# Half-width splitting of the first tile of rows, an earlier third weighing, and a later GpSimd rounding of the second expert's last weights

## The diff under test

The first tile's centring, turning and splitting are done in two halves of 256 columns, the second half through another PSUM bank, and the filling transposes after it (`WARM[3]`) are gone. In batches 1 and 2, DVE weighs the third block before `join_first` and `split_low_last`, and ACT computes its Gelu before it joins words of row tile 1. GpSimd's rounding waits for the third weighing (count FC = 3) and not for the second.

```diff
-    WARM = (30, 30, 4, 5)
+    WARM = (30, 30, 4)
+    HALF = D // 2
...
-                wait_primed(pool, a2_ready, 2 * FC * b + 2)
+                wait_primed(pool, a2_ready, 2 * FC * b + FC)
                 pool.tensor_copy(part_of(w_hi[1], 2, 1), part_of(w_raw[1], 2, 1)).then_inc(w2_rounded, 1)
...
+            def centre_first():
+
+                for place, signal in ((slice(0, HALF), half_centred), (slice(HALF, D), h_ready)):
+                    dve.tensor_scalar(h[:, place], ring_row(0, place.start, HALF), mv1[:, 0:1], None, ALU.subtract).then_inc(signal, 1)
+
+            def first_low():
+
+                lo = hT_lo[:, :, :].rearrange("p k t -> p (k t)")
+                hi = hT_hi[:, :, :].rearrange("p k t -> p (k t)").bitcast(FP32)
+                dve.wait_ge(half_high, 1)
+                dve.tensor_tensor(lo[:, 0:HALF], hT_ps[:, 0:HALF], hi[:, 0:HALF], ALU.subtract).then_inc(half_low, 1)
+                dve.wait_ge(hT_hi_done, 1)
+                dve.tensor_tensor(lo[:, HALF:D], z_ps[:, HALF:D], hi[:, HALF:D], ALU.subtract).then_inc(hT_lo_done, 1)
...
             rows_statistics(0)
-            centre(0)
+            centre_first()
             rows_statistics(1)
             ctx_low(8)
-            h_low(0)
+            first_low()
             centre(1)
...
                 split_low(b, 1, 1)
+                weigh(b, 0, 2)
                 if joined_ahead:
                     join_first(b + 1)
                     split_low_last(b)
-                weigh(b, 0, 2)
-                if joined_ahead:
                     split_low(b, 1, 2)
...
-            h_high(0)
+            high = hT_hi[:, :, :].rearrange("p k t -> p (k t)")
+            sc.wait_ge(half_turned, 1)
+            sc.activation(high[:, 0:HALF], hT_ps[:, 0:HALF], ACT.Copy).then_inc(half_high, 1)
+            sc.wait_ge(hT_done, 1)
+            sc.activation(high[:, HALF:D], z_ps[:, HALF:D], ACT.Copy).then_inc(hT_hi_done, 1)
...
                 split_high(b, 1, 2)
-                if joined_ahead:
-                    join_words(b + 1, [1])
                 at_least(sc, last_doubled, b)
                 gelu_of(b, 0, 2, chosen)
                 if joined_ahead:
-                    join_words(b + 1, [2, 3])
+                    join_words(b + 1, [1, 2, 3])
...
                 for k in range(KD):
+                    if halfway and k == KD // 2:
+                        halfway()
                     product(k, src_hi, ctx_hi, k == 0, False)
...
-            transpose_h(0)
-            warm_up(WARM[3], z_ps)
+            pe.wait_ge(half_centred, 1)
+            for k in range(KD // 2):
+                last = pe.transpose(hT_ps[:, k * P:(k + 1) * P], h[:, k * P:(k + 1) * P], ident[:, :])
+            last.then_inc(half_turned, 1)
+            pe.wait_ge(h_ready, 1)
+            for k in range(KD // 2, KD):
+                last = pe.transpose(z_ps[:, k * P:(k + 1) * P], h[:, k * P:(k + 1) * P], ident[:, :])
+            last.then_inc(hT_done, 1)
+            pe.wait_ge(half_high, 1)
             first_product(0, 0, lambda: transpose_h(1))
```

More of the change, by code:

```diff
@@ L342, in flamingo_kernel @@
         routed, tanh_done = sem("routed"), sem("tanh_done")
+        half_centred, half_turned, half_high, half_low = sem("half_centred"), sem("half_turned"), sem("half_high"), sem("half_low")
         gwT_done, gwT_copied = sem("gwT_done"), sem("gwT_copied")
@@ L1352, in expert_of, with expert_product @@
                 return j if j < E else pe.value_load(te_i[0:1, bass.ds(j - E, 1)], min_val=0, max_val=E - 1)
-            def expert_product(e, dst, src_hi, src_lo, lo_done, count, first_wait=None, middle=None, between=None):
+            def expert_product(e, dst, src_hi, src_lo, lo_done, count, first_wait=None, middle=None, between=None,
+                               halfway=None):
                 def product(k, src, weights, first, last):
@@ L1367, in expert_product @@
                     middle()
+                if halfway:
+                    pe.wait_ge(half_low, 1)
                 pe.wait_ge(lo_done, count)
@@ L1385, in low_context, with second_half @@
                     pe.wait_ge(ctx_lo_done, by_dve_until((j + 1) * KD))
-                pe.wait_ge(hT_hi_done, j + 1)
+                def second_half():
+                    pe.wait_ge(hT_hi_done, 1)
+                if j > 0:
+                    pe.wait_ge(hT_hi_done, j + 1)
                 at_least(pe, a_ready, j if j > 1 else 0)
@@ L1392, in first_product @@
                 expert_product(e, z_bank(j), hi, lo, hT_lo_done, j + 1, low_context if j < E else None,
-                               middle).then_inc(z_done, 1)
+                               middle, halfway=second_half if j == 0 else None).then_inc(z_done, 1)
             def second_product(j, e, between=None):
```

## The computation

```python
tid = clip(token_ids, 0, VOCAB - 1); expert_ids = minimum(tid // (VOCAB // E), E - 1)
for e in range(E):                       # E = 4, ctx[e] is 512 x 512
    g = silu(einsum('bsd,fd->bsf', h, ctx[e])); u = einsum('bsd,fd->bsf', h, ctx[e])
    out = where(expert_ids == e, einsum('bsf,df->bsd', g * u, ctx[e]), out)
x = x + tanh(g_xattn[0]) * out           # h = layernorm(x)
...
gate_logits = einsum('bd,ed->be', h2.mean(axis=1), gate_W)   # h2 = layernorm(x)
topk_vals, topk_idx = top_k(softmax(gate_logits), 2); topk_vals /= topk_vals.sum()
h = gelu(einsum('bsd,bkdf->bksf', h2, W1[topk_idx]) + b1[topk_idx])
eo = einsum('bksf,bkfd->bksd', h, W2[topk_idx]) + b2[topk_idx]
x = x + tanh(g_ffn[0]) * einsum('bk,bksd->bsd', topk_vals, eo)
```

## Where the time went without the edit

| | |
|---|---|
| time before, median of 3 (lowest, highest) | 271.71 us (271.53, 271.77) |
| profiled execution: its time, its span | 271.93 us, 270.0 us |
| busy: PE, DVE, ACT, POOL | 98%, 78%, 54%, 42% of the span |
| granted TensorE clock, mean | 0.998 of full speed |
| PE waiting for DVE `gate_sums` (L923) | 0.6 us, 2 times |
| PE waiting for DVE `ctx_lo` (L987) | 0.5 us, 2 times |

### Its profile

How to read it: one execution, slowest core, us unless ns; L and a number is a source line. 1 busy time by engine, 2 the same in 40 slices (tenths; PEclk the granted TensorE clock), 3 DMA queues, 4 the chain that set the end, 5 groups by cost and what they waited for, 6 DMA issues and landing times.

```text
span 270.0 us, 4432 instructions
## 1 busy us (share of the span) xinstructions
PE 264.0 (98%) x1335; PEld 216.9 (80%) x1335; DVE 211.9 (78%) x456; ACT 146.7 (54%) x210; POOL 112.3 (42%) x172
## 2 busy tenths in 40 slices
PE   8999999999999999999999999999999999999995
PEld 8888888888888888888887878886788767888783
DVE  8799978898888899588779588889487884867164
ACT  4745332476777777774467043896284943444120
POOL 6585156557666566355540035320283211900010
PEclk9999999999999999999999999999999999999999
DMA  6880034256567956332973515997299605940004
GB/s 194 302 270 21 0 113 163 79 117 158 135 144 124 301 142 134 78 78 82 293 236 121 173 59 152 296 236 230 73 331 168 197 0 138 307 163 0 0 0 155
DMA packets 45282, 40.24 MB, mean 149 GB/s; under 512 B 25256, under 2 KB 33710, under 8 KB 45260
## 3 DMA queue, kind: packets, MB, share of 16 engines
q1 hardware_dynamic: 42048, 29.83, 41.0%
q0 software_dynamic: 3040, 9.98, 12.2%
q10 hardware_dynamic: 172, 0.15, 0.2%
HBM read 25.52 MB, written 9.19 MB: 129 GB/s over the span
## 4 chain that ended last, share of the span: by engine, by line
PE 79%; DVE 8%; DMA 4%; ACT 3%; issue 2%; SPq 1%; POOL 1%; DVEq 0%; ACTq 0%
PE bank L1357 39%; PE bank L1331 9%; PE bank L1333 9%; PE bank L1332 9%; PE bank L1348 3%; PE bank L1409 3%; DMA raw_ctx<-in_ctx 2%; DMA w_raw<-in_L_ffn_W 2%; DVE ctx_lo L904 1%; PE bank L1339 1%; PE bank L1512 1%; DVE w_hi L947 1%; PE bank L1545 1%; PE bank L1544 1%; DVE x_even L995 1%
## 5 line engine op out<-in xcount | busy, mean ns | idle before, releaser
L1331 PE MATMUL bank<-w_lo,ctx_hi 128*128 128x512 f32 x80 | 31.6, 395 | 0.5 <-DVE ctx_lo L987 0.5
L1333 PE MATMUL bank<-w_hi,ctx_lo 128*128 128x512 f32 x80 | 31.2, 390 | 0.0
L1332 PE MATMUL bank<-w_hi,ctx_hi 128*128 128x512 f32 x80 | 31.2, 390 | 0.0
L1211 ACT ACTIVATE act<-bank,tables 128x512 f32<-128x512 f32 x16 | 11.0, 686 | 33.0 <-PE bank L1333 33.0
L1087 ACT ACTIVATE aT_hi<-bank 128x512 fp32r<-128x512 f32 x18 | 10.8, 598 | 25.9 <-PE bank L1348 25.8
L1204 ACT ACTIVATE w_hi<-w_raw 128x512 fp32r<-128x512 f32 (+3 forms) x22 | 21.1, 977 | 6.5 <-DMA w_raw<-in_L_ffn_W 5.4
L1331 PE MATMUL bank<-ctx_lo,w_hi 128*128 128x512 f32 x60 | 23.6, 393 | 0.0
L1357 PE MATMUL bank<-ctx_hi,hT_hi 128*128 (+1 forms) x80 | 23.4, 415 | 0.1
L550 POOL DMA_INDIRECT x_scratch<-x_ring,put_rows x17 | 21.5, 1266 | 4.8 <-POOL x_ring L549 4.6
L549 POOL TENSOR_TENSOR x_ring<-x_ring,half 128x1 f32<-128x1 f32 x17 | 11.0, 648 | 29.9 <-DVE x_ring L766 29.9
L1332 PE MATMUL bank<-ctx_hi,w_hi 128*128 128x512 f32 x60 | 23.4, 390 | 0.0
(11 more groups left out here) (238 smaller groups left out, 660.7 us busy)
## 6 DMA issues: line engine op xcount, KB each, us to landing
raw_ctx<-in_ctx SPq DMA_DIRECT2D x4, 1024.0 KB, 7.7
w_raw<-in_L_ffn_W SPq DMA_DIRECT2D x8, 512.0 KB, 4.8
x_even<-x_scratch SPq DMA_DIRECT2D x8, 257.0 KB, 4.8
w_raw<-in_L_ffn_W SPq DMA_DIRECT2D x8, 256.0 KB, 4.0
w_raw<-in_L_ffn_W SPq DMA_DIRECT2D x4, 448.0 KB, 3.5
out<-x_even SPq DMA_DIRECT2D x7, 256.0 KB, 2.3
w_raw<-in_L_ffn_W SPq DMA_DIRECT2D x4, 384.0 KB, 6.1
x_odd<-x_scratch SPq DMA_DIRECT2D x4, 257.0 KB, 4.8
```

The source lines that it names most:

```text
L1211: sc.activation(act[:, c % 2, :], hid_ps[k % 2][:, :], ACT.Gelu, bias=b1_of(s, c, slice(0, P), chosen[s])).then_inc(gelu_done, 1)
L1331: pe.matmul(dst, s_hi, m_lo, start=first, stop=False)
L1332: pe.matmul(dst, s_hi, m_hi, start=False, stop=False)
L1333: return pe.matmul(dst, s_lo, m_hi, start=False, stop=last)
```

## Measured

The kernel now needs 0.51% more time.

| | before | after |
|---|---|---|
| time, median (lowest, highest), 7 runs each | 271.71 us (271.53, 273.5) | 272.8 us (272.54, 275.5) |
| ratio after to before, 95% interval | | 1.0051 (1.0033 to 1.0069) |
| profiled execution: time, span | 271.93 us, 270.0 us | 272.7 us, 270.7 us |
| PE waiting for the third weighing (`ctx_lo`) | 0.5 us, 2 times | none |
| PE waiting for the gate sums | 0.6 us, 2 times | 3.1 us, 2 times |

The kernel became slower, by 1.09 us in the medians. The profile shows one gain and one larger loss.

A forecast was written before the change was run, and what follows sets the result against it. The prediction took PE to bound the kernel nearly everywhere (98% busy), so only its few stalls matter. Its terms summed as 271.71 - 0.45 + 0.85 = 272.1 us, range 271.2 to 272.7 us.

The forecast's parts named there:

- both its terms: The first tile's gain of 0.45 us, and a loss of about 0.85 us over batches 1 and 2.
- First step: First tile: with halves PE starts its product near 17.22 and not 17.68; gain 0.45 us, kept.
- Second step: Batches 1 and 2: earlier weighing removes PE's stall of about 0.5 us, but PE only reaches the gate-sum stall sooner.
- Third step: Batches 1 and 2: with GpSimd's rounding after the third weighing, gate sums come 0.4 us later each, about 0.85 us lost.
- The way to the other side: Copies do not collide with the rounding, VectorE loses nothing, only the first tile's gain is left: 271.2 us; chance of faster 0.15.

## Looking back

### Why the prediction was wrong

The forecast was 272.1 us, a time within 0.2% as the likeliest case, with 272.7 us as the upper end. The measured time was 272.8 us against 271.71 us before, 0.5% slower. The signs of both its terms were right; one term was mis-sized, and that is where the error lies: the late rounding was to cost 0.85 us and cost 1.52 us (272.8 us against 271.28 us without it), while everything else in the change was to gain 0.45 us and gained 0.43 us (271.28 us against 271.71 us).

**The main cause of the measured outcome** is that GpSimd's rounding of the second expert's last weights now waits for the third weighing. DVE must have the rounded weights before it splits them, and the splits stand ahead of the gate sums that PE waits for. With GpSimd released by the second weighing again, and all else of the change kept, the kernel took 271.28 us and not 272.8 us, and PE waited 1.6 us and not 3.1 us for the gate sums.

**First step: tile 0 in halves gains 0.45 us.** It held but for one small point. ScalarE's half took 0.38 us (0.37 forecast) and PE started its product 0.46 us sooner. VectorE's later work was to fit just in time for tile 1, but tile 1's centring came too late by 0.10 us, so the trace keeps 0.36 us. The kernel with the halves alone took 271.11 us, 0.58 us under the kernel before.

**Second step: the earlier weighing removes one stall of PE and makes the next one longer, with no net gain.** It held: with halves and earlier weighing but the early rounding, the gate sums reached PE 9.39 and 9.40 us behind the third hidden block in batches 1 and 2, with the halves alone 9.40 us both times. The two kernels took 271.28 and 271.11 us, with intervals that overlap.

**Third step, the one that failed: the late rounding makes the gate sums 0.4 us later in each of two batches, 0.85 us together.** The mechanism was the one forecast, down to the second join copy that GpSimd holds; only its size was off. Counted from the third hidden block, PE's logits matmul, which needs the gate sums, came at 10.14 us in both batches. Before, it came at 9.52 us in batch 1 and 9.41 us in batch 2: 0.62 + 0.73 = 1.35 us in the two traces. With the early rounding put back it is 9.39 and 9.40 us, which makes 1.49 us, and the medians of that pair differ by 1.52 us. Three things made the term too small:
- The Gelu was taken to start almost with the end of the matmul: two Gelus of 0.68 us that end at 180.74 start at 179.38, 0.43 us behind the start of the last matmul (178.95). It started 178.97 - 178.36 = 0.61 us behind it: 0.18 us more on a path that had no slack any more.
- From the end of the weighing to the end of the first join copy, behind which the rounding gets free of DVE, the forecast left 0.30 us (182.06, and 183.7 less the 1.34 us of the rounding). It was 0.38 us: the weighing ended at 181.65, and the two copies, of 0.46 and 1.75 us, ended at 183.67, so the second began at 181.92 and the first ended at 182.03. The rest was sized right. The rounding ended 1.32 us behind the first copy (183.35), and the splits started 0.35 us behind the rounding (183.70), as forecast. All in all the splits started 5.34 us behind the last matmul and not 5.10 us, and the split of the last 1024 columns 6.65 us behind it and not 6.45 us, so that each batch lost 0.2 us more than the forecast 0.4 us.
- The cost was read in batch 1, whose 9.52 us was the slower of the two; batch 2 had 9.41 us, and the change brings both to the same 10.14 us. That is 0.11 us more. In batch 1 of the kernel before, DVE came to the split behind the second weighing 0.11 us later against PE: 0.11 us ahead of the last matmul (178.84 against 178.95), where it was 0.22 us in batch 2 (211.08 against 211.30). With the change that no longer counts, as DVE stands idle for the Gelu in both batches (0.61 and 0.62 us), and the path starts from PE.

**The way to the other side** (the copies do not collide with the rounding, nothing is lost, 271.2 us) did not come. With the copies moved out of the rounding's way the kernel still took 272.04 us, as DVE then idles 1.73 us for the rounding. That shows that the collision was not the whole cost (0.31 of 0.74 us per batch), and that without it the change would still not have gained.

On the collision, "SBUF — State Buffer" of the Trainium skill, section "SBUF: two separate sides", says that DVE and GpSimd share one port pair as an exclusive lock, which whoever starts first keeps for its whole instruction; of DVE's instructions it names those in a two-port mode, and those with two inputs in SBUF against a GpSimd instruction that reads SBUF. This case's rows agree: a 256-column subtraction of two SBUF inputs takes 0.42 us or 1.69 us, and a 16-bit copy 0.46 us or 1.76 us, by whether it falls behind GpSimd's rounding. In which mode the copy ran, no row shows.

What stays open: the trace of the halves alone places 0.36 us of its 0.58 us at tile 0; the rest is not placed and may be the spread of the runs.

### What to carry to other kernels

When an operation is moved so that it no longer holds another engine, ask who waits for its result: here 1.27 us of holding was removed on DVE, and the result came 0.74 us later where it was needed. A wait of PE that is removed is worth nothing when PE then only reaches the next wait sooner; what counts is when the last producer ahead of that next wait is done. Read the path from the engine's last free point, for every batch that repeats it, and with the start of a successor as the trace shows it, not the end of its predecessor.

### What the runs showed of the hardware

- DVE and GpSimd nearly shut each other out: with the copies apart from the rounding, two 16-bit copies of 128x512 took 0.79 us; with the rounding between them 2.10 us. The rounding took 1.47 us by itself, 1.54 us when it was issued during the first copy, and 1.78 us when a subtraction of DVE still ran for 0.44 us; in the last two it ended 1.32 and 1.34 us behind that DVE instruction. Durations of the copies in the kernel after, in ns (min/median/max):

```profile
L928 DVE COPY joined<-words_T x4: 456/1105/1759, 181.6 to 214.9; 128x512 uint16<-128x512 uint16 x4
```

- ScalarE began the Gelu 0.21 us after the end of the matmul that released it, as the chain of waits of the kernel after has both (the end of a matmul is modelled there, not measured):

```profile
178.52 0.24 PE bank L1350
...
178.97 0.06 ACT act_last L1234
```
